# Four of eight weight chunks quantized during the weight setup instead of inside the token loop

**Profile.** The page is one execution under the profiler, slowest core; times in us unless marked ns, Lnnn a source line. Parts: engine busy times, 40 slices in busy tenths (PEclk is TensorE's granted clock), DMA queues, the critical chain, the costliest instruction groups (busy, mean ns, idle before and its releaser), DMA issues.

```text
span 1459.9 us, 16243 instructions; the slowest of 8 cores (1450.7 to 1459.9 us)
## 1 busy us (share of the span) xinstructions
PE 882.9 (60%) x4288; PEld 365.3 (25%) x4288; DVE 635.3 (44%) x869; ACT 339.5 (23%) x569; POOL 253.1 (17%) x167
## 2 busy tenths in 40 slices
PE   1436484764847558766657648647747657656534
PEld 1322232332323223222212213213213212122111
DVE  1013515335153451256365265375374464464472
ACT  2442222222222222403203103103113112122100
POOL 3100000000000000214115024033033033042042
PEclk9999796977969778878878779779779769679667
DMA  7652203022030212300310400400400400300001
GB/s 119 98 85 87 74 29 101 15 87 64 38 101 15 87 44 87 116 1 1 105 40 1 144 1 1 145 1 0 145 0 1 144 0 1 115 1 35 24 1 57
DMA packets 21652, 80.74 MB, mean 55 GB/s; under 512 B 2112, under 2 KB 2112, under 8 KB 19520
## 3 DMA queue, kind: packets, MB, share of 16 engines
q1 hardware_dynamic: 10752, 50.33, 10.8%
q0 software_dynamic: 10816, 29.37, 8.0%
HBM read 62.92 MB, written 25.17 MB: 60 GB/s over the span
## 4 chain that ended last, share of the span: by engine, by line
PE 41%; DVE 25%; issue 9%; PEldq 6%; ACT 5%; DMA 4%; DVEq 3%; POOLq 3%; PEld 2%; POOL 1%; ACTq 0%
PE mmA L579 9%; PE mmB L579 8%; PEldq L1107 5%; PE mmA L730 5%; PE mmB L730 4%; DVE qfm L831 3%; PE mmA L849 3%; DMA wstage<-wqkv 3%; POOLq L1107 3%; PE mmB L849 2%; ACT xdT L1037 2%; DVE x_st L866 2%; DVE vtm L615 2%; DVE y_q L947 2%; DVE y_q L967 2%
## 5 line engine op out<-in xcount | busy, mean ns | idle before, releaser
L615 DVE CAST vtm<-mmB 128x512 bf16<-128x512 f32 x64 | 44.3, 692 | 262.8 <-PE mmB L579 262.8
L978 POOL TENSOR_TENSOR w_q<-y_q,c_q 128x1024 f32<-128x1024 f32 x32 | 74.8, 2339 | 460.3 <-DVEq L1107 460.3
L849 PE MATMUL mmA<-wpT,attsb 128*128 128x512 bf16 x256 | 86.4, 498 | 97.0 <-DVEq L1107 84.2
L579 PE MATMUL mmA<-wkvT,lnT 128*128 128x512 bf16 x512 | 133.8, 409 | 4.2 <-issue 4.2
L377 PE MATMUL stg_ps<-ident,wstage 128*128 128x128 bf16 x320 | 40.5, 307 | 145.5 <-DVEq L1107 77.5
L579 PE MATMUL mmB<-wkvT,lnT 128*128 128x512 bf16 x512 | 121.5, 380 | 0.0
L1051 PE MATMUL mmA<-wdT,xdT 128*128 128x512 bf16 x256 | 64.9, 399 | 78.2 <-ACTq L1107 61.1
L730 PE MATMUL mmA<-lnT,wqT 128*128 128x512 bf16 x256 | 72.3, 433 | 62.4 <-DVEq L1107 62.4
L888 ACT ACTIVATE sqv_s<-mv_s 128x1 f32<-128x1 f32 x32 | 6.5, 204 | 339.5 <-DVEq L1107 339.5
L595 ACT ACTIVATE sqs<-mmA 128x512 f32<-128x512 f32 x64 | 38.3, 598 | 188.4 <-PE mmA L579 188.4
L990 POOL TENSOR_TENSOR y_q<-w_q,c_q 128x1024 f32<-128x1024 f32 x32 | 75.2, 2349 | 34.8 <-DVEq L1107 34.8
(11 more groups left out here) (112 smaller groups left out, 1374.8 us busy)
## 6 DMA issues: line engine op xcount, KB each, us to landing
x_st<-x SPq DMA_DIRECT2D x16, 2048.0 KB, 11.5
out<-x_st POOLq DMA_DIRECT2D x8, 2048.0 KB, 7.6
lnt_scratch<-lnT SPq DMA_DIRECT2D x8, 1024.0 KB, 5.1
lnT<-lnt_scratch SPq DMA_DIRECT2D x8, 1024.0 KB, 12.0
wstage<-wqkv POOLq DMA_DIRECT2D x12, 512.0 KB, 7.0
sqs<-wffn POOLq DMA_DIRECT2D x8, 512.0 KB, 4.1
wstage<-wproj POOLq DMA_DIRECT2D x4, 512.0 KB, 6.5
sel_all<-ones64r POOLq DMA_DIRECT2D x16, 0.1 KB, 3.0
```

The lines of the kernel that those rows point to most:

```text
L579: r = te.matmul(bank[:], lnT_sl[:, c * 512 + t * 128:c * 512 + (t + 1) * 128], wkvT[:, c * 2048 + ob * 512:c * 2048 + (ob + 1) * 512], sta ...
L615: return lambda v: v.tensor_copy(vtm_ap[:, (ob - 2) * 512:(ob - 1) * 512], bank[:])
L849: te.matmul(bank[:], attsb[:, c * 512 + tb * 128:c * 512 + (tb + 1) * 128], wpT[:, c * 1024 + ocb * 512:c * 1024 + (ocb + 1) * 512], start ...
L978: return lambda g: g.tensor_tensor(wb, yb, cb, ALU.add)
```

**Timings so far.**

| what | value |
|---|---|
| time, median of 2 runs | 1464.12 us (1457.2 to 1471.04) |
| profiled execution: time / span of the slowest core | 1461.7 us / 1459.9 us |
| span of the 8 cores | 1450.7 to 1459.9 us |
| PE / PEld / DVE / ACT / POOL busy | 60 / 25 / 44 / 23 / 17% |
| pair load to landing, 512 KB written (median) | 7.0 us (W_qkv), 6.5 us (W_proj) |
| FFN chunk load to landing (median of 8) | 4.1 us |
| last ACT copy of the setup starts | 100.43 us from the span's start |
| one token block of phase 1 | about 61 us |

**Task.**

```python
x = x + attn(layernorm(x), W_qkv, W_proj, b_proj)      # x: (8, 4096, 1024) f32
x = x + ffn(layernorm(x), weight, bias)

def attn(x, ...):                                      # 16 heads of 64
    q, k, v = split(x @ W_qkv.T)
    q, k = exp(-0.5 * q**2), exp(-0.5 * k**2)
    kv = einsum('bhnd,bhne->bhde', k, v)               # sum over all tokens
    z = 1 / (einsum('bhnd,bhd->bhn', q, k.sum(tokens)) + 1e-6)
    return einsum('bhnd,bhde,bhn->bhne', q, kv, z) @ W_proj.T + b_proj

def ffn(x, weight, bias):                              # weight: (1024, 1024)
    return dequant(mx_quant(x)) @ dequant(mx_quant(weight)).T + bias
# mx_quant: per block of 32, scale = max|t| / 7.5, values to the nearest FP6 (e2m3)
```

**Change tried.** Chunks 32 to 35 are emitted in the setup, one after every fourth pair (after pairs 3, 7, 11 and 15); token blocks 0 to 3 do chunks 36 to 39, and blocks 4 to 7 do none.

```diff
     for k in range(16):
         emit_wpair(2 * k)
+        if k % 4 == 3:
+            emit_ffn_chunk(32 + k // 4)
 
...
         p1_tile(TPS - 1)
-        emit_ffn_chunk(32 + st)
+        if st < 4:
+            emit_ffn_chunk(36 + st)
         sws = [(lnev, lnev.n)]
```

**Forecast.** The prediction took PE's in-order wait for DVE to bound phase 1 and a load, transposes, reload chain to bound the setup. Price +44 to +48 us against gain -44 to -48 us cancel, giving 1465 us, range 1453 to 1478.

**Effect.** Run time went up by 0.95%.

The changed kernel takes 1471.95 us (median of its runs) against 1457.46 us for the kernel before; the ratio is 1.0095 with a 95% interval of 1.0064 to 1.0127. So the change makes the kernel slower by 14 us, about 1%, with the same work done.

A forecast was written before the change was run, and what follows sets the result against it.

The forecast's parts named there:

- phase 1 loses PE's wait for DVE in four blocks: Token blocks 4 to 7: without their chunk, matmuls start some 0.3 us after the transposes, 10.9 us saved each, about 44 us.
- a warmer clock: Phase 1, first key/value matmul group, 3.57 us at half clock: at best another 1 us a block comes back.
- the setup is a chain in which a chunk costs its latency: Setup: load, transposes, reload over two staging slots; each chunk puts 10.9 + 1.0 us between a pair and its reload.
- the size of the price: Setup: chunks 32, 33 and 35 pay 12 us each, chunk 34 some 8 to 12; 44 to 48 us.
- the chunk's own load (4.1 us) hides: Setup: loading a moved chunk takes 4.1 us but adds nothing to the price.
- the forecast's upper end: Setup: 48 us, the top of the 44 to 48 us price forecast for the four moved chunks.
- some 8 to 12: Setup, chunk 34: price of some 8 to 12 us instead of 12, as pair 12 loads beside it.
- The strongest way to slower: Setup: loads leaving together land about 3 us later each time; 60 us price against 42 gain, 1482 us; slower by over 2%: 3%.
- The two cancel: Whole kernel: setup +44 to +48 us against phase 1 -44 to -48 us; nothing after phase 1 moves.

**Why the prediction was right in its shape and off in its sizes.**

The main cause of the measured outcome, 1471.95 us against 1457.46 us before, is that each moved chunk's quantization (11 us on DVE) was put into a chain of loads and transposes that had no room for it. The setup loads a pair of weight blocks, transposes it, and reloads the slot; PE takes its work in order. With the chunk in half of a pair slot, PE waits for DVE, the reload waits for PE, and PE then waits for the reload. That made the setup 52 us longer on the median core, while phase 1 became 40 us shorter (42 on core 2). With the chunks left out of the setup altogether the kernel took 1413.21 us, so the gain alone is 45 us and the price 58.7 us. With the same work done, but the chunks staged outside the pair slots, and loaded and quantized two pairs earlier, the setup was only 6 us longer than before and the kernel took 1424.18 us. That shows that the cost lay in where load and quantization stood in the chain and not in their work: 47.8 us of the 58.7 us vanish by it. That most of this is the quantization, the kernel with one copy in its place shows: 1435.09 us, 37 us less.

The steps of the prediction, one by one:

- That phase 1 loses PE's wait for DVE in four blocks was right: the gap between the last token transposes and the first key/value matmul fell from 11.2 to 0.6 us on core 2. The size was a little high. 44 us were forecast, 48 with a warmer clock; phase 1 became 42 us shorter on core 2. The matmuls start 0.58 us behind the transposes and not 0.3. The warmer clock did not come: in token block 5 of core 2 the first matmul group took 3.57 us (3.54 before) and the second 2.31 us (1.90 before), so that block gave back 0.4 us.
- That the setup is a chain in which a chunk costs its latency, and not an idle stretch that could take it for nothing, was right. With the quantization replaced by one copy of 0.69 us the kernel took 1435.09 us, 37 us less, where four times 11 us of quantization had been taken out.
- The step that missed is the size of the price, forecast as 44 to 48 us. On core 2 the chunks cost 12.4, 14.7, 12.0 and 12.6 us, 51.7 in all. The term put at nothing, "the chunk's own load (4.1 us) hides", failed for the first two chunks on all eight cores. There the load landed 6.0 to 8.3 us after its issue, and the quantization started 0.2 us behind the landing: 3.4 to 4.6 us after the slot was free for the first chunk and 1.0 to 3.5 us after it for the second (3.4 and 1.67 us on core 2). For the last two it hid, and the quantization started 0.1 us after the slot was free. The 4.1 us were the median of eight loads in the kernel before; the first of those, the one issued right behind a pair's load, had taken 6.0 to 7.4 us there too. How much of the 3.7 us above the forecast's upper end the late loads make was not isolated.
- That the third chunk could be cheaper, "some 8 to 12", as the next pair loads beside it, was right only at its upper end: it cost 12.0 us. The pair was there, but PE takes its queue in order and waited 11.16 us for DVE before the chunk's transposes, and that alone set the next pair 11.9 us back.
- The strongest way to slower was put as loads that leave together and land 3 us later. Of the two pair loads issued together behind the first chunk, the first landed after 5.8 us (median over the cores), as the same pair's did before, and the second after 7.8 us, where it had been 6.0. So the second is later, by 2 us and not 3, and on core 2 PE did not wait for it, since it was still busy with the first pair (landed at 54.05, PE ready for it at 54.95). On core 2 it was not the cause. In the kernel with the copy PE waited 8.53 us there for the first of the two; that was not isolated.
- "The two cancel" therefore missed by some 14 us: the setup took 52 us more and phase 1 40 to 42 us less, instead of 44 to 48 on both sides, and the slowest of eight cores sets the time. By the kernels' times the chunks in the setup cost 58.7 us, by the medians of the setup's end 53.4 us. Of the other 5 us 3 lie in phase 2 of the kernel without them. The rest may be the spread of the setup's end over the cores, 7.7 us in the changed kernel (145.5 to 153.2) and 3.9 us without the chunks; it was not isolated. The predicted time was also counted from a median of two runs, 1464.12 us, of which one (1471.04 us) was high; nine of eleven runs lie between 1456.4 and 1459.6 us. That is why 1465 us seems closer to the 1471.95 us than the forecast change, about nothing, is to the measured 14 us. That part of the closeness is luck.

How the 58.7 us divide, by the kernels' times: 47.8 us are position. Of these 15.3 us go when the chunks are staged outside the pair slots and PE's order is kept (1456.62 us), and 32.4 us more when load and quantization start two pairs ahead of the transposes (1424.18 us). The last 11 us remain with the chunks in the setup at all; 7.4 us of them are in the setup, which has 4 us more of PE work and another 512 KB to load for each chunk, and about 3 us in phase 2, where the kernel without the chunks multiplies by zeros.

The Trainium skill, "DMA: Bandwidth & Descriptors", in the section "Rules for kernel authors", advises to issue a load early, compute, and wait for it late. The runs agree, for the load and the quantization together: the second chunk, loaded and quantized two pairs earlier, left PE a wait of 1.5 us, for ACT, where it had been 9.7 us for DVE followed by 6.2 us for the reload.

**What to carry to other kernels.**

A stretch in which an engine is idle is not a place for its work if the stretch is a chain of latencies: ask what the moved work waits for, what waits for it, and whether the queue and the buffer it takes stand in the chain. Work moved there needs a buffer of its own and a distance between its start and its use that covers its latency; here these two turned a loss of 14 us into a gain of 34 us. Where price and gain are both some 45 us and nearly cancel, the difference is decided by the small terms, such as a load that lands 1 to 5 us late, and deserves a wider range.

**What the runs showed of the hardware that was not expected.**

Removing an idle gap of 10.6 us ahead of the matmuls did not warm TensorE's clock for them. Before the change the granted clock was 0.50 through the gap (479.0 to 490.2 us on core 7) and the first group took 3.57 us. Without the gap it was 0.50 from 440.4 to 449.2 us on core 2, through four groups of transposes of 1.01 us that start 1.5 to 2.9 us apart, and the first group took 3.57 us again. The second group, 1.90 us in the same block before, took 2.31 us, at a granted clock of 0.81.

A chunk's load of 512 KB, issued 0.7 us behind a pair's load, landed 6.0 to 8.3 us after its issue for the first two chunks of the changed kernel; in token blocks 0 to 3, with no pair load beside them, such loads took 3.6 to 4.6 us.

In the changed kernel's profiled execution cores 6 and 7 needed about 5 us more for each of the first three token blocks than the others; the granted clock in one such stretch of core 6 was 0.86. No run here explains it.
